# Joining the second attention with the shared expert in a four-layer kernel, with later value products and gathers that add

## The diff under test

1. The barrier between a2 and s2 is taken away. Four steps of the shared expert's pipeline (gate and up products of tiles 0 to 2, and what follows them) are placed among the last slots of a2 on TensorE, ScalarE and VectorE; its down weight is loaded once the last output projection is done; the router's arithmetic and the scatters move by some steps, and GpSimd keeps a copy of X's first two tiles for them.
2. In a2 a batch's router products stand one slot later, behind the output projection of the next batch instead of ahead of it.
3. In a0 the value products, and with them all that follows in a batch, stand one slot later (LATE); the stage has one slot more.
4. In a3 the gathers add the rows to X themselves (compute_op=ALU.add), and VectorE's additions go; VectorE still waits for them before the row statistics.

```diff
...
+        LATE = dict(a0=1, a2=0, a3=0)
...
-            return UNITS * b + 11
+            return UNITS * b + 12
...
-            return range(gather_slot(0, 0, 0, 1) if stage in FED_FROM else 0, transpose_slot(B - 1) + (2 if stage == "a2" else 1))
+            return range(gather_slot(0, 0, 0, 1) if stage in FED_FROM else 0, transpose_slot(B - 1) + LATE[stage] + (3 if stage == "a2" else 1))
...
+        def first_tile(body, s):
+
+            body((s, s % 2, s // 2), lambda lag: lag <= s)
+
+        def tile_pipeline(engine, body, tiles, depth, begun=0):
+
+            warm = 3 if begun else -(-depth // 2) + 1
+            for s in range(begun, 2 * warm):
+                first_tile(body, s)
             with engine.Fori(warm, tiles // 2) as i:
                 for j in range(2):
                     body((i * 2 + j, j, i), lambda lag: True)
...
-            sp.wait_ge(stage_done, 4 * ST["a2"])
-
+            sp.wait_ge(o_psum, SUM["a2"] + B)
             sp.dma_start(shared_wd.rearrange("p (c d) -> p c d", c=4),
-                         a["L2_sdT"].rearrange("(c p) d -> p c d", p=P)).then_inc(shared_loaded, 16)
+                         a["L2_sdT"].rearrange("(c p) d -> p c d", p=P)).then_inc(down_loaded, 16)
...
-                                after(pool, gathered_used, FED[stage] + b - 1 if b >= 2 else 0)
-                                pool.indirect_dma_start(
-                                    YG[stage][b % 2][:, t, k], None, BUFS[fed][1][:, :],
-                                    bass.IndirectOffsetOnAxis(ap=slot_u[:, k, b * T + t:b * T + t + 1], axis=0)
-                                ).then_inc(gathered[b % 2], 16)
+                                rows_of = bass.IndirectOffsetOnAxis(ap=slot_u[:, k, b * T + t:b * T + t + 1], axis=0)
+                                if stage == "a3":
+                                    pool.indirect_dma_start(X[:, b * T + t], None, BUFS[fed][1][:, :], rows_of,
+                                                            compute_op=ALU.add).then_inc(gathered[b % 2], 16)
+                                    continue
+                                after(pool, gathered_used, b - 1 if b >= 2 else 0)
+                                pool.indirect_dma_start(YG[b % 2][:, t, k], None, BUFS[fed][1][:, :],
+                                                        rows_of).then_inc(gathered[b % 2], 16)
 
...
-                                            XD[:, t % 2], None).then_inc(scattered[t % 2], 16)
+                                            XD[:, 2 + t if t < 2 else t % 2], None).then_inc(scattered[t % 2], 16)
...
             attention("a2")
-            end_stage(pool, "a2")
+            pool.wait_ge(ot_ready, NU)
+            pool.tensor_copy(XD[:, 2:4], X[:, 0:2]).then_inc(raw_kept, 1)
             triangle()
             pool.wait_ge(slots_zeroed, ZEROED)
             scatter_again()
...
-                end_stage(act, stage)
+                    if stage == "a2" and s == NU:
+                        act.wait_ge(s_taken, u0 + NU)
+                        first_tile(shared_tile, 0)
+                    if stage == "a2" and s in (NU + 2, NU + 5, NU + 6):
+                        first_tile(shared_tile, {NU + 2: 1, NU + 5: 2, NU + 6: 3}[s])
+
+                if stage != "a2":
+                    end_stage(act, stage)
...
-                    if stage == "s2" and isinstance(i[0], int) and i[0] == 1:
-                        act.wait_ge(route_dve, 1)
-                        act.activation(score[:, :], top[:, 0], ACT.Tanh, scale=0.5).then_inc(route_act, 1)
...
+                    if stage == "s2" and isinstance(i[0], int) and i[0] == 4:
+                        act.wait_ge(route_dve, 1)
+                        act.activation(score[:, :], top[:, 0], ACT.Tanh, scale=0.5).then_inc(route_act, 1)
...
+            def experts(stage, body, begun=0):
+
+                tile_pipeline(act, body, NT if stage == "s2" else SLOTS[stage], 2, begun)
                 end_stage(act, stage)
 
-            experts("e1")
+            shared_tile = expert_tile("s2")
...
-            experts("s2")
-            experts("e2")
+            experts("s2", shared_tile, 4)
+            experts("e2", expert_tile("e2"))
...
+                if stage == "a3":
+                    return
...
-                        x, y = X[:, b * T + t], YG[stage][b % 2][:, t, k]
-                        if stage == "a2":
-                            last = dve.scalar_tensor_tensor(out=x, in0=y, scalar=gate[:, k, b * T + t:b * T + t + 1], in1=x,
-                                                            op0=ALU.mult, op1=ALU.add)
-                        else:
-                            last = dve.tensor_tensor(x, x, y, ALU.add)
+                        x = X[:, b * T + t]
+                        last = dve.scalar_tensor_tensor(out=x, in0=YG[b % 2][:, t, k],
+                                                        scalar=gate[:, k, b * T + t:b * T + t + 1], in1=x,
+                                                        op0=ALU.mult, op1=ALU.add)
                 last.then_inc(gathered_used, 1)
...
-                    if bl is not None and stage == "a2":
-                        dve.wait_ge(lg_psum, bl + 1)
-                        dve.tensor_copy(LG[:, bl * T:(bl + 1) * T], PS[:, BANK_X, 0:T * E].rearrange("p (t e) -> p t e", t=T)).then_inc(lg_copied, 1)
-                    if s % 2 == 0 and 4 <= s <= NU + 2:
-                        scaled_outputs((s - 4) // 2)
+                    if bl is not None and stage == "a2" and bl < B - 2:
+                        logits_copied_from(bl)
+                    if (s - LATE[stage]) % 2 == 0 and 4 <= s - LATE[stage] <= NU + 2:
+                        scaled_outputs((s - LATE[stage] - 4) // 2)
...
-                dve.drain()
-                end_stage(dve, stage)
+                    if stage == "a2" and s == NU + 3:
+                        first_tile(shared_tile, 1)
+                    if stage == "a2" and s == NU + 4:
+                        logits_copied_from(B - 2)
+                        first_tile(shared_tile, 2)
+                    if stage == "a2" and s == NU + 7:
+                        first_tile(shared_tile, 3)
+                        logits_copied_from(B - 1)
+                        one_expert()
+                dve.drain()
+                if stage != "a2":
+                    end_stage(dve, stage)
...
-                    if stage == "s2" and isinstance(i[0], int) and i[0] < 3:
-                        (one_expert, tiles_of_experts, slots_of_rows)[i[0]]()
-                    if stage == "s2" and live(2):
+                    if stage == "s2" and isinstance(i[0], int):
+                        if i[0] == 4:
+                            tiles_of_experts()
+                        if i[0] == 5:
+                            slots_of_rows()
+                            for t in range(2):
+                                rows_out_of_x(t, 2 + t, 0, XD[:, 2 + t])
+                            for t in (2, 3):
+                                rows_out_of_x(t, t % 2, 0)
+                        if i[0] == 3:
+                            dve.wait_ge(raw_kept, 1)
+                    if stage == "s2" and (not isinstance(i[0], int) or i[0] >= 6) and live(2):
                         rows_out_of_x(i[0] - 2, i[1], (i[2] - 1) * 16)
...
-                    if bl is not None and stage == "a2":
+                    if bl is not None and stage == "a2" and bl != B - 2:
                         next_logits(bl)
...
-                    if 3 <= s < NU + 3:
-                        values(s - 3)
+                    if 0 <= s - 3 - LATE[stage] < NU:
+                        values(s - 3 - LATE[stage])
...
-                    bo = batch_at(out_proj_slot, s)
+                    bo = batch_at(out_proj_slot, s - LATE[stage])
                     if bo is not None:
                         out_projection(bo)
-                    for slot_of, which in ((in_transpose_slot, "in"), (transpose_slot, "out")):
...
                         transposes(s - 2)
-
-                end_stage(pe, stage)
+                    if stage == "a2" and s == NU + 1:
+                        pe.wait_ge(s_taken, u0 + NU)
+                        pe.wait_ge(shared_loaded, 16 * 2)
+                        first_tile(shared_tile, 1)
+                    if stage == "a2" and s == NU + 3:
+                        pe.wait_ge(pt_ready, u0 + NU)
+                        first_tile(shared_tile, 2)
+                        next_logits(B - 2)
+                    if stage == "a2" and s == NU + 6:
+                        pe.wait_ge(down_loaded, 16)
+                        first_tile(shared_tile, 3)
+
+                if stage != "a2":
+                    end_stage(pe, stage)
...
-                    if stage == "s2" and isinstance(i[0], int) and i[0] == 1:
+                    if stage == "s2" and isinstance(i[0], int) and i[0] == 4:
                         counts()
...
-                if stage == "s2":
```

(67 more changed lines are left out.)

## What the kernel has to compute

```python
x = x + L0_xattn(layernorm(x), ctx, ctx, mask, bias, ...)      # stage a0
x = x + L0_ffn(layernorm(x), ...); x = x + L1_xattn(...)        # stage f, with the first router
x = x + L1_ffn(layernorm(x), w_router, w1, w2, w3)              # stage e1: 8 experts, best 2 per row
x = x + L2_xattn(layernorm(x), ctx, ctx, W, b, mask)            # stage a2
x = x + L2_ffn(layernorm(x), ...)                               # stages s2 (shared), e2 (routed)
x = x + L3_xattn(layernorm(x), ctx, ctx, Wq, Wk, Wv, Wo)        # stage a3
x = x + L3_ffn(layernorm(x), weight_int8, ...)                  # stage q3

def _L2_ffn_ref(hidden_states, gate_w, shared_gate, shared_up, shared_down, r_gate, r_up, r_down):
    def _swiglu(x, wg, wu, wd):
        return jax.nn.silu(x @ wg.T) * (x @ wu.T) @ wd.T
    x = hidden_states.reshape(-1, h)
    shared_out = _swiglu(x, shared_gate, shared_up, shared_down)
    logits = x @ gate_w.T
    top_id = jnp.argmax(logits, axis=-1)
    score = jax.nn.sigmoid(jnp.max(logits, axis=-1))
    xs = x * score[:, None]
...
    return (shared_out + routed_out).reshape(b, s, h)
```

## Baseline

| | |
|---|---|
| median of 3 runs | 1149.08 us (1148.59 to 1153.42) |
| the profiled execution: its time, its span | 1156.12 us, 1154.4 us |
| TensorE busy | 917.6 us, 79% of the span |
| VectorE busy | 570.6 us, 49% |
| ScalarE busy | 445.6 us, 39% |
| GpSimd busy | 382.6 us, 33% |
| mean granted TensorE clock | 0.879 of full speed |

### One profiled run, no edit

How to read it: one execution, slowest core, us unless ns; L and a number is a source line. 1 busy time by engine, 2 the same in 40 slices (tenths; PEclk the granted TensorE clock), 3 DMA queues, 4 the chain that set the end, 5 groups by cost and what they waited for, 6 DMA issues and landing times. The chain is left out here.

```text
span 1154.4 us, 18959 instructions
## 1 busy us (share of the span) xinstructions
PE 917.6 (79%) x5718; PEld 625.3 (54%) x5719; DVE 570.6 (49%) x1298; ACT 445.6 (39%) x874; POOL 382.6 (33%) x725
## 2 busy tenths in 40 slices
PE   6688865887699999916767759996999996867773
PEld 5455544776466666614445535663666664545541
DVE  4688854675621222238776724221111135687764
ACT  4355534653132222215544532221222224546544
POOL 5556632355300000056664511110000024566540
PEclk9799987998599999957887969998999996888885
DMA  5599003011221111139000012002111110000002
GB/s 173 181 373 384 29 1 114 10 47 42 85 71 59 59 57 59 53 75 360 29 28 10 2 36 110 23 24 68 43 44 45 41 44 19 14 11 15 2 1 74
DMA packets 72861, 84.17 MB, mean 73 GB/s; under 512 B 8299, under 2 KB 64595, under 8 KB 72787
## 3 DMA queue, kind: packets, MB, share of 16 engines
q1 hardware_dynamic: 68179, 70.65, 18.5%
q0 software_dynamic: 4608, 12.59, 3.3%
HBM read 45.73 MB, written 37.49 MB: 72 GB/s over the span
## 5 line engine op out<-in xcount | busy, mean ns | idle before, releaser
L1731 PE MATMUL PS<-WE,tmp 128*128 x496 | 186.5, 520 | 0.0
L1345 DVE TENSOR_TENSOR tmp<-PS,tmp 128x352 f32<-128x352 f32 (+1 forms) x78 | 47.4, 608 | 270.9 <-ACT tmp L902 270.7
L584 POOL TENSOR_TENSOR tmp<-tmp,small 128x616 f32<-128x616 f32 x96 | 116.6, 1215 | 114.5 <-DVE small L1028 113.9
L798 ACT ACTIVATE tmp<-PS 128x768 f32<-128x768 f32 x96 | 78.0, 812 | 140.2 <-PE PS L1526 139.7
L902 ACT ACTIVATE tmp<-PS 128x352 f32<-128x352 f32 (+1 forms) x78 | 41.5, 532 | 221.4 <-PE PS L1731 221.4
L1731 PEld LDWEIGHTS PS<-WE,tmp 128*128 128x128 f32 x496 | 91.6, 195 | 60.2 <-issue 35.8
L1753 PE MATMUL PS<-WE,tmp 128*128 (+1 forms) x418 | 101.0, 380 | 2.1 <-DVE tmp L1361 2.1
L1524 PE MATMUL PS<-ident,tmp 128*128 128x128 f32 x384 | 70.3, 313 | 39.2 <-POOL rsx L571 24.8
L549 POOL DMA_INDIRECT WE<-ys,slot_u x32 | 32.2, 1005 | 196.6 <-DMA ys<-tmp 187.9
L1425 PE MATMUL PS<-ident,XN 128*128 128x128 f32 x208 | 40.8, 329 | 62.2 <-ACT XN L734 61.9
L734 ACT ACTIVATE XN<-X,SHIFTS,RSTDS 128x256 f32<-128x256 f32 x104 | 56.6, 594 | 83.3 <-POOL SHIFTS L529 83.2
(11 more groups left out here) (251 smaller groups left out, 1678.9 us busy)
## 6 DMA issues: line engine op xcount, KB each, us to landing
xs_regions<-WE SPq DMA_DIRECT2D x11, 1536.0 KB, 13.7
ys<-tmp SPq DMA_DIRECT2D x62, 128.0 KB, 1.7
WE<-in_L_w SPq DMA_DIRECT2D x16, 352.0 KB
tmp<-xs_regions SPq DMA_DIRECT2D x39, 128.0 KB, 2.0
WE<-in_L_rgT SPq DMA_DIRECT2D x8, 512.0 KB
WE<-in_L_ruT SPq DMA_DIRECT2D x8, 512.0 KB
WE<-in_L_rdT SPq DMA_DIRECT2D x8, 512.0 KB
tmp<-xs SPq DMA_DIRECT2D x23, 128.0 KB, 2.0
```

The lines of the kernel that those rows point to most:

```text
L584: pool.tensor_tensor(sc, sc, spread(mx[:, q], SK), ALU.add).then_inc(shifted, 1)
L798: act.activation(PT[:, u % 4], PT_PSUM, ACT.Copy).then_inc(pt_ready, 1)
L1731: last = pe.matmul(PS[:, 2 * q + k, 0:F], XS[:, q, c], w, start=c == 0, stop=c == G - 1)
```

## Forecast, written ahead of the run

It took VectorE to pace a2, to be busy 73% in a3 and nearly full in a0, with TensorE waiting at the join. Terms of -14, -9, -1 and -1 us gave 1149 - 25 = 1124 us, range 1110 to 1136.

## Timing with the edit

Change in run time: -3.5%.

The kernel after takes 1109.93 us (median of 4 runs, 1106.04 to 1112.61), the kernel before 1149.3 us (1148.59 to 1153.42); the ratio is 0.9648, with a 95% interval of 0.961 to 0.9685. The change takes some 40 us off, where 25 were forecast. The profiled executions lie at 1156.12 us (before) and 1109.14 us (after), so the two traces differ by 47 us, 7 us of which are the profiled execution of before standing above its own median.

The account below looks back on a forecast made before the run.

Parts of the forecast that it names:

- the join of the second attention with the shared expert: Between a2 and s2: products of tiles 0 to 2 fill TensorE's gaps; 16 us less, 2 given back, so -14 us.
- the later router products: In a2: router products behind the next projection bring about -1 us, since VectorE paces that stage as well.
- the later value products: In a0: value products stop waiting for the same unit's copy, but VectorE is already busy and one slot is added; -1 us.
- The gathers that add: In a3: VectorE loses 16 additions, 18 us in all; about half should reach the end, -9 us.
- five slots of lead: In a3: a longer adding transfer is hidden, as it is issued five slots ahead of its use.
- The way to the other side: Late adding gathers cost a3 16 us, a0 loses 5, join only 10: about 1160 us; slower by over 0.5%: 0.03.

## Afterwards

### Why the prediction was too careful

The change takes 40 us off 1149; the forecast was 25 us off, 1124 us with a range down to 1110, and the measured 1109.93 us lies just below it. The direction and the largest cause were right. The largest part of the 40 us is the join of the second attention with the shared expert, 15 us. Two of four terms were mis-sized, by 15 us together: the later router products and the later value products, both put at nearly nothing because VectorE was taken as the limit.

**The join of the second attention with the shared expert: right.** The prediction laid the gate and up products of three tiles into TensorE's idle time around the last output projection and forecast 14 us. With the join alone the kernel took 0.987 of the time before, 15 us less. It is the largest single cause of the outcome. The working held too: with the join alone tile 0, the end of the last projection and the fourth tile lie at 671.1, 678.9 and 691.3 us, where 669, 678 and 692 were forecast, and of 18.9 us won up to the fourth tile (16 in the forecast) some 2 are given back by the last tile, as the prediction allowed. In the stretch from the last unit's transposes to the fourth tile TensorE was busy 26.8 us of 39 at a mean granted clock of 0.65; with the whole change it is busy 18.7 us of 20.5 at 1.00. With only the weight loads earlier and the barrier kept, 3 us went, and the first tile still ran at half clock (5.92 us instead of 3.60).

**The gathers that add: right in size, in part by luck.** The prediction said that half of VectorE's 18 us of additions reach the end, 9 us. With the adding gathers alone the kernel took 0.9918 of the time before, 9 us less. But the 18 us are 16 times the median; the additions were 15.1 us in all, and the half was a guess that no row bore out. In the traces the last attention and what follows it got 10 to 12 us shorter, with TensorE's granted clock at 0.81 there instead of 0.77, which the term left out. The additions were dear where GpSimd worked beside them: a pair took 0.76 us with GpSimd idle, and 2.56 us during two of GpSimd's own additions. This agrees with the Trainium skill, GPSIMD Engine Reference, section Specifications: GpSimd's SBUF interfaces are shared with VectorE, and an instruction of VectorE with two SBUF inputs contends with it. An adding gather costs GpSimd 1.61 us instead of 1.01 and lands after 3.9 us instead of 2.8, and that is hidden: no wait of VectorE for it stands in the trace. The prediction's five slots of lead hold for the first of a batch's two gathers; the second is issued three slots ahead, and that was enough. The way to the other side, a stall in each batch, did not come.

**The router products behind the next projection: the step that failed.** The prediction gave 1 us, "since VectorE paces a2 as well", a2 being the second attention, and showed no row of that stretch. Alone, this part took 0.95% off, 11 us. VectorE was busy 69.79 of 95 us there, 73%, and waited 18.2 us in five times for the output projection, while the projection waited 14.7 us in five times for VectorE's copy of the router's sums. The projection writes over those sums, in the same PSUM bank and the same columns. The copy takes 0.17 us, but it stands in VectorE's queue behind a batch's gathered additions and row statistics and the next unit's sums and scores, so in four of the batches the bank comes free 3.4 to 3.8 us late, the projection then runs at half clock (3.75 us instead of 1.99), and VectorE stands idle meanwhile, 4.01 us ahead of the residual that needs the projection. Neither engine was the limit; the loop between them was. With the router products later, VectorE's wait fell to 2.8 us. That it is the time of the copy, and not the order of the products, was shown by leaving the order and moving only the copy to ScalarE: 15 us less (0.9868). The Trainium skill, PSUM — Partial Sum Buffer, section PSUM bank collisions raise a hardware error, has the rule to guard PSUM with semaphores by bank and quadrant, and not by address; no run here shows what other columns of a shared bank would do.

**The later value products in the first attention: the second step that failed.** The prediction gave 1 us, as VectorE was busy 17.09 of 20 us and a slot is added at the end. Alone, this part took 0.54% off, 6 us. A share of 85% was read as full. But the value products waited for ScalarE's copy of the same unit (7.1 us in 16 waits between 80 and 138 us), and VectorE waited for the output projection behind them 5.9 us in the same stretch. That the one wait causes the other is read off the traces and not tested by itself. With this part alone the first is gone and the second 2.5 us, a batch takes 13.7 instead of 14.5 us, and VectorE is busy 50.75 instead of 47.76 us of 58. The added slot costs little: with the whole change the lead over the kernel before is 5.7 us at ScalarE's copy for the stage's last value products and 4.3 us at its last residual; with this part alone it is 6.5 and 6.9 us, as the last projection there runs at full clock (1.97 us instead of 3.64).

**The sum.** The parts alone are worth 15, 11, 6 and 9 us, 41 together, and the whole change 40: they act in different stretches, and within the intervals they do not lean on each other. The forecast's 14, 1, 1 and 9 were 25. The errors all had one sign because both small terms were sized by a busy share, without what the engines waited for.

### What to carry to other kernels

A shared PSUM bank is given back only when its reader's queue comes to the copy, however short the copy is: ahead of every product that writes a shared bank, look at who releases it and what stands in front of that release. An engine that is busy 73 or 85% of a stretch is not the limit for that; take the waits of both engines in the stretch before a reordering is priced at nothing, and where each waits for the other, the loop between them is the limit. Where two stages meet at a barrier, price the join as the products that can be placed into the idle time, and add what the clock loses in it; here the two were 10.5 and 8.0 us of the traces' 18.5.

### What the runs showed of the hardware

- An indirect gather that adds into SBUF took GpSimd 1.61 us instead of 1.01 and landed after 3.9 us instead of 2.8 (128 rows of 1 KB).
- A pair of VectorE's 128x256 fp32 additions, with both inputs in SBUF, took 0.76 us with GpSimd idle and 2.56 us during two of GpSimd's own additions, which took 1.21 and 1.45 us.
- Taking away TensorE's longest wait of a batch in a2 did not raise the stage's mean granted clock (0.86 in both kernels from 557 to 652 us; 0.87 with the copy on ScalarE): the fall to half clock moved from the projection to the transposes behind it.
